# The router's token lists taken in two passes, over packed fours and then over tokens

**Profiler page.** The page is one execution under the profiler, slowest core; times in us unless marked ns, Lnnn a source line. Parts: engine busy times, 40 slices in busy tenths (PEclk is TensorE's granted clock), DMA queues, the critical chain, the costliest instruction groups (busy, mean ns, idle before and its releaser), DMA issues.

```text
span 966.8 us, 15023 instructions
## 1 busy us (share of the span) xinstructions
PE 887.5 (92%) x4994; PEld 418.8 (43%) x5010; DVE 636.4 (66%) x1094; ACT 425.5 (44%) x1001; POOL 599.7 (62%) x520
## 2 busy tenths in 40 slices
PE   5998999959999989899999999988999999999981
PEld 4443444424443434444554455334544445454430
DVE  5886969578899887888888887971333334333322
ACT  5767777233555533766666654332211212121100
POOL 4687887448989897887777751124455455554450
PEclk9999999999999999999999999998999999999996
DMA  8499894483334234510004019978999999999978
GB/s 292 151 233 252 207 205 127 113 145 57 64 64 63 55 56 93 212 29 22 23 22 133 21 45 330 341 270 277 331 330 326 336 321 326 334 324 333 260 119 210
DMA packets 130858, 180.17 MB, mean 186 GB/s; under 512 B 75312, under 2 KB 75456, under 8 KB 130400
## 3 DMA queue, kind: packets, MB, share of 16 engines
q1 hardware_dynamic: 114112, 135.43, 46.4%
q0 software_dynamic: 16672, 43.79, 19.8%
HBM read 130.72 MB, written 35.48 MB: 172 GB/s over the span
## 4 chain that ended last, share of the span: by engine, by line
PE 48%; POOL 15%; issue 7%; DVE 6%; DMA 3%; ACT 1%; POOLq 0%; DVEq 0%; ACTq 0%
PE PS L1750 12%; PE PS L1768 8%; PE PS L1574 6%; PE PS L1545 6%; PE PS L1561 6%; POOL ARENA L775 4%; POOL ARENA L768 4%; PE PS L1718 3%; PE PS L386 2%; DMA SLAB<-odd_sum 2%; PE PS L1730 2%; DVE ARENA L1329 1%; PE PS L1508 1%; DVE ARENA L1328 1%; POOL ARENA L763 1%
## 5 line engine op out<-in xcount | busy, mean ns | idle before, releaser
L827 POOL TENSOR_TENSOR ARENA<-ARENA 128x512 f32<-128x512 f32 x128 | 130.4, 1041 | 41.4 <-DVE ARENA L1141 41.4
L1508 PE MATMUL PS<-SLAB,ARENA 128*128 128x512 bf16 x504 | 116.9, 386 | 11.5 <-DVE ARENA L1068 8.5
L1950 ACT ACTIVATE ARENA<-PS,ARENA 128x512 f32<-128x512 f32 x128 | 86.7, 685 | 38.1 <-DVE ARENA L1135 38.1
L1348 DVE TENSOR_TENSOR ARENA<-PS,ARENA 128x384 f32<-128x384 f32 x48 | 26.8, 558 | 104.2 <-ACT ARENA L2050 104.2
L2050 ACT ACTIVATE ARENA<-PS 128x192 f32<-128x192 f32 x48 | 15.9, 331 | 162.9 <-PE PS L1750 162.9
L1363 DVE TENSOR_SCALAR ARENA<-PS,ARENA 96x512 f32<-96x512 f32 x64 | 45.0, 742 | 63.2 <-PE PS L1768 52.8
L860 POOL DMA_INDIRECT ARENA<-rows,idx x64 | 59.7, 933 | 38.6 <-issue 16.8
L1508 PEld LDWEIGHTS PS<-SLAB,ARENA 128*128 128x128 bf16 x512 | 50.0, 99 | 75.7 <-issue 21.2
L1135 DVE TENSOR_REDUCE ARENA<-PS 128x2 f32<-128x1024 f32 x64 | 75.5, 1219 | 8.1 <-PE PS L1545 8.1
L867 POOL DMA_INDIRECT odd_sum<-ARENA,idx x32 | 45.6, 1425 | 56.3 <-DMA odd_sum<-ARENA,idx 55.4
L867 POOL DMA_INDIRECT out<-ARENA,idx x32 | 45.7, 1428 | 51.6 <-DMA out<-ARENA,idx 37.9
(11 more groups left out here) (282 smaller groups left out, 1740.2 us busy)
## 6 DMA issues: line engine op xcount, KB each, us to landing
SLAB<-in_L_ffn_w_gate SPq DMA_DIRECT2D x30, 384.0 KB, 13.1
SLAB<-in_L_ffn_w_up SPq DMA_DIRECT2D x30, 384.0 KB, 15.1
X<-in_L_ffn_w_down SPq DMA_DIRECT2D x14, 768.0 KB, 21.5
SLAB<-in_L_ffn_w_down SPq DMA_DIRECT2D x10, 768.0 KB, 20.3
CT<-in_L_ffn_w_gate SPq DMA_DIRECT2D x16, 384.0 KB, 15.3
CT<-in_L_ffn_w_up SPq DMA_DIRECT2D x16, 384.0 KB, 16.3
X<-in_ctx SPq DMA_DIRECT2D x4, 1024.0 KB, 8.9
XNT<-in_L_ffn_w_gate SPq DMA_DIRECT2D x16, 256.0 KB, 3.7
```

Of the source, the lines that this page charges most:

```text
L827: last = pool.tensor_tensor(prob[s % 4][:, h, :], prob[s % 4][:, h, :], rec[:, s % 4, h:h + 1].to_broadcast([P, D]), ALU.mult)
L1508: last = pe.matmul(bank(b), QT[:, par, k * P:(k + 1) * P], w[:, k, c * D:(c + 1) * D], start=(k == 0), stop=(k == KD - 1))
L1950: last = act.activation(prob[s % 4][:, h, :], bank(2 * (s % 2) + h), ACT.Exp, bias=nmax[:, s % 4, h:h + 1], accum_out=esum[:, s % 4, h:h + 1])
```

**Starting point.**

- median of 3 runs: 963.8 us (959.67 to 965.02)
- profiled execution: 968.57 us, span 966.8 us
- TensorE busy: 887.5 us (92%)
- VectorE busy: 636.4 us (66%)
- GpSimd busy: 599.7 us (62%)
- ScalarE busy: 425.5 us (44%)

**Computes.**

```python
E, K, H, F = (64, 6, 512, 192)
CAP = 2 * (T * K // E)                            # T = 512: 96 places
topk_w, topk_ids = _grouped_topk(router_logits, bias)
flat_e = topk_ids.reshape(-1)
order = jnp.argsort(flat_e)                       # by expert, in it by token
se = flat_e[order]
pos = jnp.arange(Tn * K) - jnp.searchsorted(se, se, side='left')
tok = order // K
valid = pos < CAP                                 # the first 96 tokens of an expert
buf = jnp.zeros((E, CAP + 1, H), x.dtype).at[se, slot].set(x[tok])[:, :CAP]
h = silu(einsum('ech,ehf->ecf', buf, w_gate)) * einsum('ech,ehf->ecf', buf, w_up)
out = jnp.einsum('ecf,efh->ech', h, w_down)       # then weighted and summed by token
```

**Modification.** The key table becomes a table of zeros and ones. A matmul with a 128x32 matrix `quad` (weights 1, 2, 4, 8 for four neighbouring tokens) turns it and packs four tokens into a number, so a row has 256 numbers. VectorE adds a falling place key to those that aren't zero, straight from PSUM, takes the largest 96 in twelve rounds, spreads them to 384 token candidates, and takes the largest 96 of those in twelve rounds, each over a stretch of 32 to 296 candidates. ScalarE's copies are gone. TensorE's order changes: `turn_halves` and `turn_around` come after one `shared_two` of groups 1 and 2, with three behind them, where three came before them and one behind.

```diff
-        keys = xnb.rearrange("p r d -> p (r d)")[:, 0:T // 2]
+        quads = xnb_flat[:, 0:FOURS]                       # FOURS = T // 8
+        cand = xnb_flat[:, 256:256 + 4 * CAP].rearrange("p (n j) -> p n j", j=4)
...
-                own.link(pool.iota(keyi, pattern=[[-P, NT]], base=T, channel_multiplier=-1))
+                own.link(pool.iota(place_key[0:E1], pattern=[[-16, FOURS]], base=32 * FOURS, channel_multiplier=0))
+                own.link(pool.iota(place_key[E1:2 * E1], pattern=[[-16, FOURS]], base=16 * FOURS, channel_multiplier=0))
...
+                    if i == 11:
+                        own.link(dve.scalar_tensor_tensor(out=quad, in0=ident[:, 1:P:4], scalar=2.0, in1=ident[:, 0:P:4],
+                                                          op0=ALU.mult, op1=ALU.add))
+                        for j in (2, 3):
+                            own.link(dve.scalar_tensor_tensor(out=quad, in0=ident[:, j:P:4], scalar=float(2 ** j), in1=quad,
+                                                              op0=ALU.mult, op1=ALU.add))
...
-                    dve.scalar_tensor_tensor(out=keyt[:, h], in0=ext[:, tiles, 0:E1], scalar=-1.5 * BIG, in1=spread(keyc[:, tiles], E1),
-                                             op0=ALU.is_le, op1=ALU.mult).then_inc(key_ready, 1)
+                    dve.tensor_scalar(keyt[:, h], ext[:, tiles, 0:E1], -1.5 * BIG, None, ALU.is_le).then_inc(key_ready, 1)
...
+                for r in range(4):
+                    dve.wait_ge(xn_stored[r], XN0 + 16 * NT // 8)
+                dve.wait_ge(key_turned, 2)
+                own.link(dve.scalar_tensor_tensor(out=quads, in0=bank(2)[:, 0:FOURS], scalar=0.0, in1=place_key, op0=ALU.is_gt, op1=ALU.mult))
+                dve.tensor_tensor(quads, quads, bank(2)[:, 0:FOURS], ALU.add).then_inc(key_out, 2)
                 dve.wait_ge(key_out, 2)
                 for n in range(CAP // 8):
+                    eight = quad_list[:, 8 * n:8 * n + 8]
+                    own.link(dve.max(eight, quads[:, 8 * n:FOURS]))
+                    if n < CAP // 8 - 1:
+                        own.link(dve.match_replace(quads[:, 8 * n:FOURS], eight, quads[:, 8 * n:FOURS], 0.0))
+
+                own.link(dve.tensor_copy(quad_i, quad_list))
+                dve.tensor_scalar(quad_b, quad_i, 16 * (4 * FOURS - 1), None, ALU.bitwise_and)
+                for j in range(4):
+                    last = dve.tensor_scalar(bits[:, :, j], quad_i, 2 ** j, None, ALU.bitwise_and)
+                own.link(last)
+                for j in range(4):
+                    last = dve.tensor_scalar(cand[:, :, j], quad_b, 0.25, -float(j), ALU.mult, ALU.add)
+                own.link(last)
+                own.link(dve.scalar_tensor_tensor(out=cand, in0=bits, scalar=0.0, in1=cand, op0=ALU.is_gt, op1=ALU.mult))
+
+                for n in range(CAP // 8):
                     eight = half_lists[:, 8 * n:8 * n + 8]
+                    part_n = cand_flat[:, 8 * n:32 * n + 32]
                     if n == CAP // 8 - 1:
-                        dve.max(eight, keys).then_inc(list_ready, 1)
+                        dve.max(eight, part_n).then_inc(list_ready, 1)
                     else:
-                        own.link(dve.max(eight, keys))
-                        own.link(dve.match_replace(keys, eight, keys, 0.0))
+                        own.link(dve.max(eight, part_n))
+                        own.link(dve.match_replace(part_n, eight, part_n, 0.0))
...
-                        last = pe.transpose(bank(2, 2)[:, n * P:(n + 1) * P], keyt_flat[:, n * P:(n + 1) * P], ident[:, :])
-                        if n % 4 == 3:
-                            last.then_inc(key_turned, 1)
+                        last = pe.matmul(bank(2)[:, n * P // 4:(n + 1) * P // 4], keyt_flat[:, n * P:(n + 1) * P], quad,
+                                         start=True, stop=True)
+                    last.then_inc(key_turned, 2)
...
-                for two in range(2):
-                    shared_two(1, two)
-                shared_two(2, 0)
+                shared_two(1, 0)
                 turn_halves()
                 pe.wait_ge(iota2_set, 2)
                 turn_around()
-                shared_two(2, 1)
+                shared_two(1, 1)
+                for two in range(2):
+                    shared_two(2, two)
...
-                keys_out(0)
-                keys_out(1)
```

More of the change, by code:

```diff
@@ L449, in build @@
         rsum = arena(NT)
-        keyc = arena(NT)
-        keyi = arena(NT, I32)
+        FOURS = T // 8
+        quad = arena(P // 4)
+        place_key = arena(FOURS, I32)
         rowi = arena(1, I32)
@@ L454, in build @@
         assert used[0] <= KEPT, (used[0], KEPT)
-        keys = xnb.rearrange("p r d -> p (r d)")[:, 0:T // 2]
+        xnb_flat = xnb.rearrange("p r d -> p (r d)")
+        quads = xnb_flat[:, 0:FOURS]
+        cand = xnb_flat[:, 256:256 + 4 * CAP].rearrange("p (n j) -> p n j", j=4)
+        cand_flat = xnb_flat[:, 256:256 + 4 * CAP]
+        bits = xnb_flat[:, 640:640 + 4 * CAP].bitcast(I32).rearrange("p (n j) -> p n j", j=4)
+        quad_list = xnb_flat[:, 1024:1024 + CAP]
+        quad_i = xnb_flat[:, 1120:1120 + CAP].bitcast(I32)
+        quad_b = xnb_flat[:, 1216:1216 + CAP].bitcast(I32)
         sc_b = ct_flat[:, 0:NE].rearrange("p (i e) -> p i e", e=E1)
@@ L835, in _ @@
                 row_deviations(pool, own, 3)
-                own.link(pool.iota(keyi, pattern=[[-P, NT]], base=T, channel_multiplier=-1))
+                own.link(pool.iota(place_key[0:E1], pattern=[[-16, FOURS]], base=32 * FOURS, channel_multiplier=0))
+                own.link(pool.iota(place_key[E1:2 * E1], pattern=[[-16, FOURS]], base=16 * FOURS, channel_multiplier=0))
                 own.link(pool.iota(rowi, pattern=[[0, 1]], base=T, channel_multiplier=1))
-                own.link(pool.tensor_copy(keyc, keyi))
                 pool.tensor_copy(rowf, rowi).then_inc(iota2_set, 1)
@@ L2015, in shared_out @@
                         act.activation(sh[:, n, :], bank((4, 5, 2, 3)[n]), ACT.Copy, scale=tgate[:, 3:4]).then_inc(sh_ready, 1)
-                def keys_out(h):
-                    act.wait_ge(key_turned, h + 1)
-                    act.activation(keys[:, h * D:(h + 1) * D], bank(2 + h), ACT.Copy).then_inc(key_out, 1)
                 shared_hidden(0, 0)
@@ L2023, in _ @@
                 shared_hidden(1, 0)
-                for r in range(4):
-                    act.wait_ge(xn_stored[r], XN0 + 16 * NT // 8)
-                keys_out(0)
-                keys_out(1)
                 shared_hidden(1, 1)
```

**After the run.** Faster: a run takes 0.62% less time than it did.

| | before | after |
|---|---|---|
| median | 965.55 us (959.67 to 974.89, 20 runs) | 960.23 us (954.05 to 967.41, 20 runs) |
| ratio | | 0.9938, 95% interval 0.9917 to 0.9959 |
| span of the profiled execution | 966.8 us | 956.8 us |

By the ratio the changed kernel takes 6.0 us less, with an interval of 4.0 to 8.0 us; the two medians differ by 5.3 us. The two profiled executions differ by 10.0 us, and part of that is no effect of the change: the products of the shared expert that open the router's stage (`L386`) begin at 596.63 us in the trace of before and at 594.89 in that of after, and TensorE's instructions were already that far apart in the attention ahead of it. So this start is the common zero for what follows: times "from the zero" are counted from it in each trace.

A forecast was written before the change was run, and what follows sets the result against it. VectorE's list was taken to bound the kernel where the change acts. Idle time removed (4 to 4.5 us) plus clock (1 to 2 us), less some loss in the loop, gave net 5.3 us less: 958.5 us, range 953.5 to 963.5.

The forecast's parts named there:

- The list costs 22 us instead of 29.7: VectorE's list: fours pass about 9.7 us, candidates pass 8.4, keying and spreading 3.5 to 4; 22 us for 29.7.
- The list is ready 7.5 us earlier, just as TensorE comes from the one shared product ahead of it: Before the expert loop: list start unchanged, list ready some 7.5 us earlier, near 638.5, as TensorE finishes one `shared_two`.
- Of 5.4 us of idle time 4 to 4.5 go: TensorE between 640 and 660 us: 4 to 4.5 us of its 5.4 us idle time removed.
- The clock gives 1 to 2 us back: TensorE after the idle time: granted clock, 0.76 before, should fall less, saving 1 to 2 us more.
- Some of it is lost in the loop, where weights and scattered adds press on the DMA queues: Expert loop: the earlier start carries to the end, except some lost to DMA queue pressure; no separate size given.
- It would end on the other side if gathers issued earlier collided with weights and shared stores: Before the expert loop: colliding gathers leave its start no earlier, last shared outputs come 3 us later; 966.5 us.
- the two terms: TensorE before and early in the expert loop: idle time removed, 4 to 4.5 us, and clock gain, 1 to 2 us.

**Why the prediction was right.**

The forecast was 5.3 us less, counted from a median of 963.8 us in three runs. With twenty runs the kernel before has 965.55 us; the medians fell by 5.3 us, and the ratio of the runs says 6.0 us, with an interval of 4.0 to 8.0. The main cause of the gain: VectorE's list, ready 7.5 us earlier, and TensorE's order, which asks for it two shared products (6 us) earlier and leaves three of 3 us each to fill the time of the gathers, together cut TensorE's idle time in front of the expert loop from 5.4 to 0.47 us, and the clock no longer fell there, so that the loop's first 96 products took 7.88 us instead of 9.86. Neither part does it alone: with the new list and the old order the kernel took 962.49 us (ratio 0.9991, interval 0.9956 to 1.0025), with the old list and the new order 966.37 us (1.0017, interval 0.9986 to 1.0048), both against 964.50 us. Added up, they would give 0.8 us more; together they give 6.0 us less. What the list alone is worth is known only roughly, since its interval and the whole change's (up to 0.9959) overlap by a hair; its trace shows TensorE waiting 3.4 us for the gathered rows instead of for the list.

Point by point:

- *The list costs 22 us instead of 29.7*, by a slope of 1.07 ns an element between a maximum over 66 and one over 1024. Measured: 22.4 us. The two passes took 10.3 and 8.9 us where 9.7 and 8.4 were estimated, and keying and spreading the fours 3.2 where 3.5 to 4 were, so part of the fit is errors that offset each other.
- *The list is ready 7.5 us earlier, just as TensorE comes from the one shared product ahead of it.* Measured from the start of the shared expert's products: 41.8 us instead of 49.3, and 0.5 us before TensorE asks for it. The packing matmuls took 1.87 us in the timeline, against 1.04 us for the eight transposes that they replace, and the copies that ScalarE no longer makes paid for it on the list's way.
- *Of 5.4 us of idle time 4 to 4.5 go.* This term was a little small: 4.9 us went (0.47 are left). The loop began 5.4 us earlier, since TensorE's row transposes, no longer broken up by waits, also took 1.9 us instead of 3.1, while the packing matmuls cost it 0.8 us.
- *The clock gives 1 to 2 us back.* Measured 2.0 us: 7.88 us for the loop's first 96 products instead of 9.86. That this is the clock and not late rows or weights was shown with three idle-filling matmuls in the old kernel: the loop then began where it had begun (within 0.4 us), and the same products took 7.88 us at a granted clock of 1.00, where the kernel before had 0.52 and 0.79 in the 5 us stretches there. That these 2 us reach the end is likely, not shown: that kernel took 2.7 us less by the ratio, with an interval (0.9943 to 1.0001) that just touches no difference.
- *Some of it is lost in the loop, where weights and scattered adds press on the DMA queues.* This was not borne out by the two traces. At the end of those first products the changed kernel was 7.4 us ahead. A wait late in the loop, for something that the profile doesn't name, grew from 1.5 to 3.2 us and cut the lead to 5.6 us; but by the start of the load before the final sum it was 7.7 us again (333.8 us from the start of the shared expert's products, where it had been 341.5). The 6.0 us of many runs leave room for a loss and for none.
- *It would end on the other side if gathers issued earlier collided with weights and shared stores.* In the changed kernel the DMA share was 1.03 between 640 and 650 us, and the first gathers (issued from 640.1 us on) and the shared stores (from 638.0 to 648.4) did overlap; but the rows had three shared products' time to arrive, and TensorE never waited for them.

So the path and the waits were forecast rightly, but that the medians fell by just the forecast 5.3 us is partly luck: at the loop the two terms came to 7.4 us, not 5 to 6.5, and the loss that was to bring them down is not seen.

The granted clock had two levels, as far as stretches without a change of level show it: 1.00, which is 2.4 GHz, and 0.50, 1.2 GHz, read from 645 to 650 us, in and after a wait of 7.8 us, in the run with the new order alone. The Trainium skill, "TensorE: Matmul & The Clock Gate", section "Part 1: The HAM clock gate (the "warmup" mystery)", says that the gate knows only the full and the half rate; values between them in our windows are then means over a stretch in which the level changed. The first shared product after that wait, 3.73 us instead of 1.98, nearly double, agrees with it.

**What to carry to other kernels.**

A faster step on one engine is worth what the engine that waits for it can do with the time: here TensorE's program order had to be moved together with the shorter list, and either alone brought about a microsecond or nothing that could be told from noise. Count the idle time that the waiting engine really has in front of the next stage, since that, and not what the step itself saves, sets the size of the gain: 5.4 us here, of 7.5 saved. Put independent work behind the request instead of ahead of it, so that it covers the transfers that the request sets off. On TensorE add what the products after the idle time lose at the lower clock; filling the wait with matmuls that nobody reads showed that price by itself, 2.0 us.

**What was not expected of the hardware.**

The clock fell in the kernel before although no single wait of TensorE there was longer than 1.87 us, the one for the list; the others were 0.47, 0.39, 1.29 and 1.40 us. In 1 us stretches the granted clock is 1.00 up to 655 us, 0.61 in the next and 0.50 behind it; from 651.9 us on TensorE had done nothing but two groups of row transposes of 0.72 us each, with waits for the rows around them. Transposes alone went with no fall elsewhere: 5.10 us of them without a gap, from 578.64 us in the same trace, ran at 1.00. With matmuls put into three of the waits, so that 0.82, 0.47, 0.35, 0.23 and 0.76 us were left, it stayed at 1.00.

The load of the last 1024 KB before the final sum took quite different times from trace to trace. It runs beside an add of 3072 KB that GpSimd starts 1.8 us after it in each of the five traces, so a different start doesn't explain the spread; its cause is open. In the chain of waits of the kernel before:

```profile
938.11 16.08 DMA SLAB<-odd_sum
```

In that of the changed kernel:

```profile
928.68 15.49 DMA SLAB<-odd_sum
```

In that of the old kernel with filled idle time:

```profile
932.00 21.19 DMA SLAB<-odd_sum
```

It lies on the chain that ended last, so 14.2 us (with the new list and the old order) to 21.2 us there move the end of one execution by more than the whole change does. The start of the router's stage, too, lay anywhere from 592.1 to 597.6 us in the five traces. So two traces are best compared from a common instruction in front of the change, and over its own stage only.
